# Normalise, quantise, 1x1 convolution: another order of a chunk's runs in the first pass

## The chip, the cores and the metric

The kernel runs on one core of a Trainium2 chip. The time is the device time of one execution in microseconds. Before the change it is 1858.06 us, the median of three runs (1855.08 to 1858.2).

## The reference

The input x has the shape (16, 64, 256, 256), float32, 268 MB. The output has the same shape.

```python
g = x.reshape(16, 32, 2, 256, 256)               # 32 groups of 2 channels in each image
gn = (g - mean(g)) / sqrt(var(g) + 1e-5)         # over one group's 2 * 65536 values
xc = clip(gn, -8, 8)
s = max(max(abs(xc)), 1e-8) / 127                # one scale over the whole tensor
xq = clip(round(xc / s), -127, 127) * s
sw = max(mean(abs(w)) per output channel, 1e-8)
wq = clip(round(w / sw), -1, 1) * sw
out = x + conv1x1(xq, wq)
```

The scale s needs the largest normalised value of the whole tensor, so x has to be read once for the statistics and once again for the output.

## The kernel before, in words

All of x is seen as runs of 4096 values, 16 KB each, and as 128 blocks of 128 runs, 2 MB each. There are 16 tiles, one for each image, of 8 such blocks.

There are two ways of putting 128 runs on 128 partitions. `x_rows[t, c]` gives partition p the run 8p + c of tile t, so that neighbouring partitions hold runs 128 KB apart in HBM. The second pass needs this one, since there a partition is half a channel and TensorE multiplies over channels. `x_chunks[k]` gives partition p the run p of the contiguous 2 MB block k. The first pass uses it for tiles 1 to 15, since for the statistics any order will do, as long as it is known which partition belongs to which group. A group is 32 consecutive runs, so a chunk holds 4 groups, and in it partitions 0 to 31 are one group (`BLOCK1 = 32`).

**First pass.** SyncE issues all loads in order: 8 pieces of tile 0 by `x_rows` (lines 223 and 225), of which 6 stay in SBUF for the second pass, then 120 chunks (line 231) into a ring of 6 slots (`RING1`). Before it issues the load of a slot that has been used, it waits until VectorE is done with the slot. For each chunk GpSimd adds parts of it together, 3 instructions of 512 columns (line 298). TensorE multiplies 2 other parts of the chunk (line 636) and these 3 sums (line 640), 512 columns each, in float32; the profile counts each of them as two matmuls, so 4 and 6 for a chunk. The matrix is `neg_mean1`, 128 x 128, which has -1/131072 where the row's partition and the column's partition hold the same group. So every partition gets a part of its group's negative mean. ScalarE sums that up (line 315) and squares the chunk with it as bias, in place, with the sum of squares (line 322). VectorE takes the largest square (line 493). Eight times, ScalarE and VectorE do a piece of the kept tile in between (lines 341 and 503).

At the pass's end TensorE multiplies the sums of squares with `neg_mean1` again for the variances, and the largest value over all partitions gives the scale. Later, `pick`, another 128 x 128 matrix, brings each chunk's four groups' statistics from one partition of each group to the partitions of the second pass. `pick` is copied from `heads1`, a [128, 4] table that is 1 at partition 32 j for group j.

**Second pass.** For each half of a piece, ScalarE scales to int16 (line 428), VectorE clips (line 591), TensorE multiplies with the ternary weights (line 674), VectorE adds x (line 597), and ScalarE's queue stores. Loads go by `x_rows` (line 248) into slots that stores have freed. Its loads for tile 0's last pieces and tile 1 are issued as soon as the first pass frees slots.

The small tables come from GpSimd at the start (lines 265 to 285): `own_chunk`, `in_block1` (a [128, 4] table, 1 where partition p lies in block j of 32), `in_block2`, `heads1`, two identities. VectorE widens them to `pick`, `neg_mean1` and `neg_mean2` (lines 451 to 460) before it waits for the weights.

Of the kernel before, what the change touches and what calls it, by code (L numbers as in the profile page):

```python
# [5 lines left out]
ALU = mybir.AluOpType  # L6
ACT = mybir.ActivationFunctionType
AX_X = mybir.AxisListType.X
F32 = mybir.dt.float32
BF16 = mybir.dt.bfloat16  # L10
I16 = mybir.dt.int16

P = 128
COLS = 4096
# [20 lines left out]
def preact_quant_conv_kernel(nc: bass.Bass, x: bass.AP, weight: bass.AP, out: bass.AP):  # L35
# [8 lines left out]
    group_size = C // GROUPS_NORM * PIX  # L44
# [13 lines left out]
    GC = P // (group_size // COLS)  # L58
    BLOCK1 = P // GC
    BLOCK2 = BLOCK1 // TC  # L60
    OWN = P // TC
    assert GC == 4 and BLOCK1 == 32 and BLOCK2 == 4 and OWN == GC * BLOCK2
    assert PRE + TURNS * TURN == N1 and KEPT_PARTS * PIECE == KEPT * COLS and len(FIRST_PIECES) + TURNS - 1 == KEPT_PARTS
    assert TC < EARLY <= 2 * TC and TC == RING2 and REST <= RING1

    flat = x.rearrange("b c h w -> (b c h w)")
    x_chunks = flat.rearrange("(k p f) -> k p f", p=P, f=COLS)
    x_rows = flat.rearrange("(t p c f) -> t c p f", p=P, c=TC, f=COLS)
    out_rows = out.rearrange("b c h w -> (b c h w)").rearrange("(t p c f) -> t c p f", p=P, c=TC, f=COLS)
    w_rows = weight.rearrange("o i a b -> o (i a b)")  # L70
# [1 line left out]
    with ExitStack() as ctx:  # L72
        def sb(name, shape, dt=F32):
            return ctx.enter_context(nc.sbuf_tensor(name, shape, dt))

        def sem(name):
            return ctx.enter_context(nc.semaphore(name))
# [8 lines left out]
        ints = levels[:, :, :].bitcast(BF16)  # L86
        shared = levels[:, :, :].rearrange("p h f -> p (h f)").bitcast(F32)
        folded = [shared[:, n * BANK:(n + 1) * BANK] for n in range(PIECES)]
# [25 lines left out]
        ident = sb("ident", [P, P])  # L114
        neg_mean1 = sb("neg_mean1", [P, P])
        neg_mean2 = sb("neg_mean2", [P, P])
        pick = sb("pick", [P, P])
        own_chunk = sb("own_chunk", [P, TC])
# [3 lines left out]
        def small(cols):  # L122
            taken[0] += cols
            assert taken[0] <= HALF
            return shared[:, taken[0] - cols:taken[0]]
# [3 lines left out]
        w_half = small(C // 2).bitcast(BF16)  # L129
        w_tern = small(P // 2).bitcast(BF16)  # L130
        ident_bf = small(P // 2).bitcast(BF16)
        in_block1 = small(P // BLOCK1)
        in_block2 = small(P // BLOCK2)
        heads1 = small(P // BLOCK1)
        parity = small(2)

        product = ctx.enter_context(nc.psum_tensor("product", [P, 2, HALF], F32))
        banks = product[:, :, :].rearrange("p h (b n) -> p (h b) n", n=BANK)
# [10 lines left out]
        filled = sem("filled")  # L149
        masked = sem("masked")  # L150
        masks_ready = sem("masks_ready")
        ident_ready = sem("ident_ready")
        matrices_ready = sem("matrices_ready")
# [41 lines left out]
        def slot1(i):  # L195
            return (i + SHIFT) % RING1

        def loads1(i, t):
            first = [k for k in range(RING1) if slot1(k) == slot1(i)][0]
            return t * (16 * TURN // RING1) + 16 * ((i - first) // RING1 + 1)  # L200
# [62 lines left out]
        @block.gpsimd  # L263
        def _(pool):
            pool.memset(own_chunk[:, :], 1.0).then_inc(filled, 1)
            pool.memset(in_block1, 1.0).then_inc(filled, 1)
            pool.memset(in_block2, 1.0).then_inc(filled, 1)
            pool.memset(heads1, 0.0).then_inc(filled, 1)
            pool.memset(ident[:, :], 0.0).then_inc(filled, 1)
            pool.memset(ident_bf, 0.0).then_inc(filled, 1)  # L270
            pool.memset(eps[:, :], GN_EPS).then_inc(filled, 1)
            pool.wait_ge(filled, 7)

            for m, width, n in ((ident[:, :], 1, P), (ident_bf, 1, P), (heads1, BLOCK1, P // BLOCK1)):
                pool.affine_select(out=m, in_=m, compare_op=ALU.not_equal, fill=1.0, base=0,
                                   pattern=[[-width, n]], channel_multiplier=1).then_inc(ident_ready, 1)
            tables = [(own_chunk[:, :], OWN), (in_block1, BLOCK1), (in_block2, BLOCK2)]
            for table, width in tables:
                pool.affine_select(out=table, in_=table, compare_op=ALU.is_ge, fill=0.0, base=0,
                                   pattern=[[-width, P // width]], channel_multiplier=1).then_inc(masked, 1)  # L280
            pool.wait_ge(masked, 3)
            for table, width in tables:
                pool.affine_select(out=table, in_=table, compare_op=ALU.is_ge, fill=0.0, base=width - 1,
                                   pattern=[[width, P // width]], channel_multiplier=-1).then_inc(masks_ready, 1)

            def fold(g, t):
                i = REST + g
                chunk = ring[:, slot1(i), :]
                pool.wait_ge(grouped[slot1(i)], loads1(i, t))
                for n in range(PIECES):  # L290
                    if isinstance(t, int) and t == 0 and g == 0:
                        pool.wait_ge(first_summed, 1)
                    elif n + 1 < PIECES:
                        pool.wait_ge(piece_summed, t * (TURN * (PIECES - 1)) + ((g - 1) * (PIECES - 1) + n + 1))
                    else:
                        pool.wait_ge(part_made, t * TURN + g)
                    a = PLAIN + n * BANK
                    pool.tensor_tensor(folded[n], chunk[:, a:a + BANK], chunk[:, a + FOLD:a + FOLD + BANK],  # L298
                                       ALU.add).then_inc(x_folded, 1)

            for g in range(PRE):
                fold(g, 0)
            with pool.Fori(0, TURNS) as t:
                for g in range(PRE, PRE + TURN):
                    fold(g, t)

        @block.scalar
        def _(act):
# [39 lines left out]
                nc.scalar.activation(var_eps[:, first:first + cols], var_ps[:, first:first + cols], ACT.Identity,  # L348
                                     scale=-1.0, bias=eps[:, :]).then_inc(var_kept, 1)

            act.wait_ge(filled, 7)
            nc.scalar.activation(amax[:, 7:8], eps[:, :], ACT.Sqrt)
            for i in range(REST):
                squares_of_rest(i)
# [87 lines left out]
        def _(dve):  # L442
            steps = [0]

            def then(instruction):
                steps[0] += 1
                instruction.then_inc(vec_step, 1)
                dve.wait_ge(vec_step, steps[0])
# [4 lines left out]
                                    .broadcast_to([P, TC, GC, BLOCK2]),  # L453
                                    1.0, None, ALU.mult).then_inc(matrices_ready, 1)
            then(nc.vector.tensor_reduce(parity, ident[:, :].rearrange("p (i h) -> p h i", h=2), AX_X, ALU.add))
            dve.wait_ge(masks_ready, 3)
            for m, table, width in ((neg_mean1, in_block1, BLOCK1), (neg_mean2, in_block2, BLOCK2)):
                nc.vector.tensor_scalar(m[:, :].rearrange("p (q e) -> p q e", e=width),
                                        table.rearrange("p (q e) -> p q e", e=1).broadcast_to([P, P // width, width]),
                                        -1.0 / group_size, None, ALU.mult).then_inc(matrices_ready, 1)  # L460

            dve.wait_ge(w_loaded, 32)
            then(nc.vector.tensor_reduce(w_small[:, 0:1], w_dup, AX_X, ALU.add, apply_absolute_value=True))
            then(nc.vector.tensor_scalar(w_small[:, 1:2], w_small[:, 0:1], 1.0 / C, QUANT_EPS, ALU.mult, ALU.max))
# [12 lines left out]
            for c in range(TC):  # L477
# [3 lines left out]
                else:  # L481
# [3 lines left out]
                                                    ALU.add, ALU.add, accum_out=first_sums[:, c:c + 1]))  # L485
            nc.vector.tensor_reduce(first_sum[:, :], first_sums[:, :], AX_X, ALU.add).then_inc(first_summed, 1)  # L486
            dve.wait_ge(first_mean_made, 1)
            nc.vector.tensor_copy(group_stats[:, 0, 0:1], first_mean_ps).then_inc(first_mean_kept, 1)  # L488

            def maxima(g, t):  # L490
                k = t * TURN + g
                dve.wait_ge(squared, k + (REST + 1))
                nc.vector.tensor_reduce(square_maxs[:, bass.ds(k + 1, 1)], ring[:, slot1(REST + g), :], AX_X,  # L493
                                        ALU.max).then_inc(maxed, 1)

            def maxima_of_rest(i):
                dve.wait_ge(squared, i + 1)
                nc.vector.tensor_reduce(first_sq_maxs[:, i:i + 1], ring[:, slot1(i), :], AX_X,
                                        ALU.max).then_inc(maxed, 1)

            def maxima_of_kept(j):
                dve.wait_ge(kept_squared, j + 1)
                nc.vector.tensor_reduce(first_sq_maxs[:, bass.ds(j + REST, 1)], kept_squares, AX_X,  # L503
                                        ALU.max).then_inc(kept_maxed, 1)
# [214 lines left out]
```

## Time and profile before

| | |
|---|---|
| median of three runs | 1858.06 us |
| the profiled execution | 1858.08 us |
| its span | 1856.3 us |
| VectorE busy | 1337.8 us, 72% |
| ScalarE busy | 1096.5 us, 59% |
| TensorE busy | 1057.3 us, 57% |
| GpSimd busy | 451.3 us, 24% |
| read from HBM, written to it | 524.32 MB, 268.44 MB |
| mean rate over the span | 427 GB/s |

A profile is one execution. The span goes from the first to the last instruction. Busy times are added up over the instructions of an engine. The first pass lasts from 0 to about 645 us, the second from there to the end.

### The profile page before, as it was taken

The numbers are of one execution on the slowest core, as the hardware profiler recorded it, in microseconds if no ns is written. First come the engines' busy times: TensorE is split into PE (matmuls) and PEld (weight loads), VectorE is DVE, ScalarE is ACT, GpSimd is POOL, SyncE is SP. The second block draws the span as 40 slices with busy tenths as digits, with TensorE's granted clock in tenths as the row PEclk, the third lists the DMA queues.
The fourth block names the chain that finished last, engine by engine and source line by source line (L and its number), as shares of the span: only waits on it lengthen the run. The fifth ranks groups of instructions, "written<-read, shape, count | busy, mean of one in ns | idle before, by whom it ended". The sixth has DMA issues, their size and how long they took to land.

```text
span 1856.3 us, 10200 instructions
## 1 busy us (share of the span) xinstructions
PE 1057.3 (57%) x2222; PEld 314.2 (17%) x2239; DVE 1337.8 (72%) x707; ACT 1096.5 (59%) x797; POOL 451.3 (24%) x380
## 2 busy tenths in 40 slices
PE   0999999999999756433343334333433343334332
PEld 0333333333333211100000000000000000000000
DVE  4899999999999999755565556655655565556554
ACT  0999999999999777534344434443444344434442
POOL 0777777777777500000000000000000000000000
PEclk9999999999999955555555555555555555555555
DMA  9999999999999999999999999999999999999998
GB/s 407 429 428 428 429 429 427 428 429 429 429 429 427 428 416 430 431 429 431 431 430 432 431 430 431 432 430 432 431 430 433 430 431 431 430 431 432 430 431 352
DMA packets 54892, 792.90 MB, mean 427 GB/s; under 512 B 6241, under 2 KB 6241, under 8 KB 6241
## 3 DMA queue, kind: packets, MB, share of 16 engines
q1 hardware_dynamic: 36000, 524.30, 66.3%
q10 hardware_dynamic: 18880, 268.48, 33.8%
q8 instruction: 4, 0.07, 0.0%
q14 instruction: 8, 0.06, 0.0%
HBM read 524.32 MB, written 268.44 MB: 427 GB/s over the span
## 4 chain that ended last, share of the span: by engine, by line
DMA 66%; DVE 16%; issue 6%; ACT 4%; POOL 3%; another core or an unknown queue 2%; PE 2%; SPq 0%; DVEq 0%; ACTq 0%; POOLq 0%
DMA out_dram<-ring 36%; DMA ring<-in_x_dram 31%; DVE square_maxs L493 6%; DVE ring L597 6%; POOL levels L298 3%; ACT levels L428 2%; PE product L640 1%; DVE first_sq_maxs L503 1%; DVE levels L591 1%; ACT ring L322 1%; ACT product L315 0%; PE product L636 0%; ACT product L341 0%; SPq L223 0%
## 5 line engine op out<-in xcount | busy, mean ns | idle before, releaser
L674 PE MATMUL product<-levels,w_lhsT 128*128 128x512 bf16 x1007 | 478.4, 626 | 705.2 <-DVE levels L591 701.9
L428 ACT ACTIVATE levels<-ring,tile_affine 128x2048 int16<-128x2048 f32 x240 | 490.2, 2087 | 586.6 <-DMA ring<-in_x_dram 573.9
L597 DVE SCALAR_TENSOR_TENSOR ring<-product,out_scale,ring 128x2048 f32<-128x2048 f32 (+1 forms) x258 | 600.2, 2327 | 0.1
L493 DVE TENSOR_REDUCE square_maxs<-ring 128x4096 f32 (+1 forms) x119 | 524.5, 4418 | 27.7 <-ACT ring L322 23.4
L298 POOL TENSOR_TENSOR levels<-ring 128x512 f32<-128x512 f32 x360 | 448.9, 1275 | 183.1 <-DMA ring<-in_x_dram 180.4
L591 DVE TENSOR_SCALAR levels<-levels 128x2048 bf16<-128x2048 int16 (+1 forms) x258 | 176.1, 683 | 439.7 <-ACT levels L428 437.6
L322 ACT ACTIVATE ring<-ring,group_stats 128x4096 f32<-128x4096 f32 x119 | 441.5, 3710 | 12.5
L640 PE MATMUL product<-levels,neg_mean 128*128 128x512 f32 x720 | 364.8, 617 | 12.2
L674 PEld LDWEIGHTS product<-levels,w_lhsT 128*128 128x128 bf16 x1024 | 110.3, 130 | 1072.5 <-DVE levels L591 818.3
L636 PE MATMUL product<-ring,neg_mean 128*128 128x512 f32 x480 | 236.7, 616 | 3.3 <-DMA ring<-in_x_dram 3.2
L640 PEld LDWEIGHTS product<-levels,neg_mean 128*128 128x128 f32 x720 | 118.7, 189 | 239.3 <-POOL levels L298 205.6
L636 PEld LDWEIGHTS product<-ring,neg_mean 128*128 128x128 f32 x480 | 82.1, 190 | 148.6 <-issue 127.9
L315 ACT ACTIVATE product<-product 128x512 f32<-128x512 f32 x120 | 69.5, 579 | 18.3 <-PE product L640 18.0
L421 ACT ACTIVATE tile_affine<-act_affine 128x2 f32 (+1 forms) x30 | 6.1, 204 | 51.4 <-DVE ring L597 51.4
L406 ACT ACTIVATE levels<-ring,act_affine 128x2048 int16<-128x2048 f32 x14 | 29.2, 2090 | 12.4 <-DVE ring L597 6.8
L335 ACT ACTIVATE ring<-ring,group_stats 128x4096 f32<-128x4096 f32 x2 | 7.4, 3700 | 42.7 <-DVE group_stats L488 42.7
L484 DVE SCALAR_TENSOR_TENSOR product<-ring 128x2048 f32<-128x2048 f32 x8 | 18.4, 2298 | 12.4 <-DMA ring<-in_x_dram 12.3
L503 DVE TENSOR_REDUCE first_sq_maxs<-product 128x3072 f32 x8 | 26.8, 3348 | 0.0
L315 ACT ACTIVATION_READ_ACCUMULATOR product<-product (+1 forms) x120 | 22.5, 188 | 0.0
L341 ACT ACTIVATE product<-ring,group_stats 128x3072 f32 x8 | 22.4, 2806 | 0.0
L322 ACT ACTIVATION_READ_ACCUMULATOR ring<-ring,group_stats (+1 forms) x119 | 22.1, 186 | 0.0
L644 PE MATMUL product<-first_sum,neg_mean 128*128 128x1 f32 x2 | 0.6, 362 | 31.8 <-DVE first_sum L486 31.8
(83 smaller groups left out, 51.9 us busy)
## 6 DMA issues: line engine op xcount, KB each, us to landing
ring<-in_x_dram SPq DMA_DIRECT2D x250, 2048.0 KB, 16.2
out_dram<-ring ACTq DMA_DIRECT2D x126, 2048.0 KB, 43.5
out_dram<-ring ACTq DMA_DIRECT2D x4, 1024.0 KB, 7.2
levels<-in_L_conv_weight_dram ACTq DMA_DIRECT2D x2, 16.0 KB, 8.9
```

What stands on the lines that cost most here:

```text
L298: pool.tensor_tensor(folded[n], chunk[:, a:a + BANK], chunk[:, a + FOLD:a + FOLD + BANK], ALU.add).then_inc(x_folded, 1)
L315: nc.scalar.activation(parts_ps[g % 2], parts_ps[g % 2], ACT.Copy, accum_out=group_stats[:, 0, bass.ds(k + 1, 1)]).then_inc(mean_kept, 1)
L322: nc.scalar.activation(chunk, chunk, ACT.Square, bias=group_stats[:, 0, bass.ds(k + 1, 1)], accum_out=square_sums[:, bass.ds(k + 1, 1)]).t ...
L406: nc.scalar.activation(levels[:, h, :], halves[:, 2 * s + h, :], ACT.Identity, bias=act_affine[:, 1, 0:1], scale=act_affine[:, 0, 0:1]).th ...
L428: nc.scalar.activation(levels[:, h, :], halves[:, 2 * s + h, :], ACT.Identity, bias=tile_affine[:, a, 1, :], scale=tile_affine[:, a, 0, :] ...
L493: nc.vector.tensor_reduce(square_maxs[:, bass.ds(k + 1, 1)], ring[:, slot1(REST + g), :], AX_X, ALU.max).then_inc(maxed, 1)
L503: nc.vector.tensor_reduce(first_sq_maxs[:, bass.ds(j + REST, 1)], kept_squares, AX_X, ALU.max).then_inc(kept_maxed, 1)
L591: nc.vector.tensor_scalar(ints[:, h, at], levels[:, h, at], QMAX, -QMAX, ALU.min, ALU.max).then_inc(clip_done, 1)
L597: nc.vector.scalar_tensor_tensor(part, product[:, h, at], out_scale[:, :], part, ALU.mult, ALU.add).then_inc(combined, 1)
L636: pe.matmul(parts_ps[g % 2], neg_mean1[:, :], ring[:, slot1(i), n * BANK:(n + 1) * BANK], start=(n == 0), stop=False)
L640: pe.matmul(parts_ps[g % 2], neg_mean1[:, :], folded[n], start=False, stop=(n + 1 == PIECES)).then_inc(piece_summed if n + 1 < PIECES else ...
L674: mm = pe.matmul(product[:, h, n * BANK:(n + 1) * BANK], w_lhsT[:, :], ints[:, h, n * BANK:(n + 1) * BANK], start=True, stop=True)
```

## The change

In `x_chunks` the 128 runs of a chunk are counted as 8 times 16, and the 16 is put first: partition p = 8 j + q gets the run 16 q + j. So partitions 0 to 7 get the runs 0, 16, 32, ..., 112, partitions 8 to 15 get 1, 17, 33, ..., and so on. Run r belongs to group r / 32, so now partition p belongs to group (p mod 8) / 2: partitions 0 and 1 of each eight are the first group, 2 and 3 the second (`SPAN = 2`). The tables follow. `in_block1` goes, with its memset and its two selects on GpSimd. `in_group`, [128, 4], comes from a VectorE reduction of the identity, and `neg_mean1` is widened from it. `heads1` is 1 at partition 2 j for group j.

```diff
+AX_XY = mybir.AxisListType.XY
+    SPAN = 8 // GC
     flat = x.rearrange("b c h w -> (b c h w)")
-    x_chunks = flat.rearrange("(k p f) -> k p f", p=P, f=COLS)
+    x_chunks = flat.rearrange("(k q j f) -> k j q f", q=8, j=P // 8, f=COLS)
...
-        in_block1 = small(P // BLOCK1)
+        in_group = small(GC)
-        heads1 = small(P // BLOCK1)
+        heads1 = small(GC)
...
-            pool.memset(in_block1, 1.0).then_inc(filled, 1)
-            pool.wait_ge(filled, 7)
+            pool.wait_ge(filled, 6)
-            for m, width, n in ((ident[:, :], 1, P), (ident_bf, 1, P), (heads1, BLOCK1, P // BLOCK1)):
+            for m, width, n in ((ident[:, :], 1, P), (ident_bf, 1, P), (heads1, SPAN, GC)):
-            tables = [(own_chunk[:, :], OWN), (in_block1, BLOCK1), (in_block2, BLOCK2)]
+            tables = [(own_chunk[:, :], OWN), (in_block2, BLOCK2)]
-            pool.wait_ge(masked, 3)
+            pool.wait_ge(masked, 2)
...
-            act.wait_ge(filled, 7)
+            act.wait_ge(filled, 6)
...
-            dve.wait_ge(masks_ready, 3)
-            for m, table, width in ((neg_mean1, in_block1, BLOCK1), (neg_mean2, in_block2, BLOCK2)):
-                nc.vector.tensor_scalar(m[:, :].rearrange("p (q e) -> p q e", e=width),
-                                        table.rearrange("p (q e) -> p q e", e=1).broadcast_to([P, P // width, width]),
-                                        -1.0 / group_size, None, ALU.mult).then_inc(matrices_ready, 1)
+            dve.wait_ge(masks_ready, 2)
+            then(nc.vector.tensor_reduce(in_group, ident[:, :].rearrange("p (j g e) -> p g j e", g=GC, e=SPAN),
+                                         AX_XY, ALU.add))
+            nc.vector.tensor_scalar(neg_mean1[:, :].rearrange("p (j g e) -> p j g e", g=GC, e=SPAN),
+                                    in_group.rearrange("p (j g e) -> p j g e", j=1, e=1)
+                                    .broadcast_to([P, P // 8, GC, SPAN]),
+                                    -1.0 / group_size, None, ALU.mult).then_inc(matrices_ready, 1)
+            nc.vector.tensor_scalar(neg_mean2[:, :].rearrange("p (q e) -> p q e", e=BLOCK2),
+                                    in_block2.rearrange("p (q e) -> p q e", e=1).broadcast_to([P, P // BLOCK2, BLOCK2]),
+                                    -1.0 / group_size, None, ALU.mult).then_inc(matrices_ready, 1)
```

## Rows read from the trace of the kernel before

**Rows 1.** The page: span, busy time, and the slices (tenths; GB/s).
```profile
span 1856.3 us, 10200 instructions
PE 1057.3 (57%) x2222; PEld 314.2 (17%) x2239; DVE 1337.8 (72%) x707; ACT 1096.5 (59%) x797; POOL 451.3 (24%) x380
DVE  4899999999999999755565556655655565556554
DMA  9999999999999999999999999999999999999998
```
**Rows 2.** DMA view, 15 to 44 us, then 44 to 600 us: totals; load queue's share.
```profile
DMA packets 853, 12.40 MB, mean 428 GB/s; under 512 B 96, under 2 KB 96, under 8 KB 96
q1 hardware_dynamic: 853, 12.40, 100.3%
...
DMA packets 16354, 238.16 MB, mean 428 GB/s; under 512 B 1817, under 2 KB 1817, under 8 KB 1817
q1 hardware_dynamic: 16349, 238.10, 100.6%
```
**Rows 3.** Timeline of VectorE, first tile: start, duration, instruction, idle time before.
```profile
23.21 2.30 DVE L484 SCALAR_TENSOR_TENSOR product<-ring 128x2048 f32<-128x2048 f32 x1 [2.11 <-DMA ring<-in_x_dram]
...
28.12 2.30 DVE L484 SCALAR_TENSOR_TENSOR product<-ring 128x2048 f32<-128x2048 f32 x1 [2.56 <-DMA ring<-in_x_dram]
...
42.80 2.30 DVE L484 SCALAR_TENSOR_TENSOR product<-ring 128x2048 f32<-128x2048 f32 x1 [2.54 <-DMA ring<-in_x_dram]
```
**Rows 4.** Timeline of GpSimd: its three adds of a chunk, four of 120 chunks.
```profile
67.26 3.74 POOL L298 TENSOR_TENSOR levels<-ring 128x512 f32<-128x512 f32 x3 [1.15 <-DMA ring<-in_x_dram]
...
107.54 3.75 POOL L298 TENSOR_TENSOR levels<-ring 128x512 f32<-128x512 f32 x3 [1.23 <-DMA ring<-in_x_dram]
...
176.06 3.74 POOL L298 TENSOR_TENSOR levels<-ring 128x512 f32<-128x512 f32 x3 [1.16 <-DMA ring<-in_x_dram]
...
631.62 3.74 POOL L298 TENSOR_TENSOR levels<-ring 128x512 f32<-128x512 f32 x3 [1.16 <-DMA ring<-in_x_dram]
```
**Rows 5.** The page's costliest groups: busy us, mean ns of one | idle before.
```profile
L493 DVE TENSOR_REDUCE square_maxs<-ring 128x4096 f32 (+1 forms) x119 | 524.5, 4418 | 27.7 <-ACT ring L322 23.4
L298 POOL TENSOR_TENSOR levels<-ring 128x512 f32<-128x512 f32 x360 | 448.9, 1275 | 183.1 <-DMA ring<-in_x_dram 180.4
L322 ACT ACTIVATE ring<-ring,group_stats 128x4096 f32<-128x4096 f32 x119 | 441.5, 3710 | 12.5
L315 ACT ACTIVATE product<-product 128x512 f32<-128x512 f32 x120 | 69.5, 579 | 18.3 <-PE product L640 18.0
L503 DVE TENSOR_REDUCE first_sq_maxs<-product 128x3072 f32 x8 | 26.8, 3348 | 0.0
L315 ACT ACTIVATION_READ_ACCUMULATOR product<-product (+1 forms) x120 | 22.5, 188 | 0.0
L322 ACT ACTIVATION_READ_ACCUMULATOR ring<-ring,group_stats (+1 forms) x119 | 22.1, 186 | 0.0
```
**Rows 6.** Line 231: issue in ns (min/median/max), landing; and SyncE's waits (us, times, longest).
```profile
L231 SPq DMA_DIRECT2D ring<-in_x_dram x120: 327/333/4233, 4.9 to 619.7; - x120
DMA to landing us min/median/max: 11.2/14.6/48.9
...
SPq L231 <- DVE square_maxs L493: 495.1, 114, 8.4
```
**Rows 7.** Windows: busy us (count) of each engine, TensorE's granted clock, DMA share, GB/s.
```profile
200.00:400.00 200.00, 195.58 (x410) 67.41 (x408) 191.46 (x45) 191.19 (x171) 153.29 (x123) 1.00 1.01 428
600.00:680.00 80.00, 54.29 (x117) 17.25 (x117) 74.09 (x58) 62.24 (x54) 27.11 (x22) 0.78 1.01 420
1000.00:1400.00 400.00, 153.27 (x323) 35.47 (x328) 237.81 (x165) 169.29 (x92) 0.00 (x0) 0.50 1.01 431
```
**Rows 8.** Timeline of TensorE: a chunk's first four matmuls, at the start and later.
```profile
47.66 3.78 PE L636 MATMUL product<-ring,neg_mean 128*128 128x512 f32 x4 [1.66 <-DMA ring<-in_x_dram]
...
54.95 1.88 PE L636 MATMUL product<-ring,neg_mean 128*128 128x512 f32 x4
```
**Rows 9.** Timeline of the start: the small tables, and the waits for the weights.
```profile
2.37 0.38 POOL L279 TENSOR_SCALAR_AFFINE_SELECT levels<-levels 128x4 f32<-128x4 f32 x2
2.46 0.28 DVE L455 TENSOR_REDUCE levels<-ident 128x2 f32<-128x128 f32 x1
2.97 0.35 POOL L283 TENSOR_SCALAR_AFFINE_SELECT levels<-levels 128x4 f32<-128x4 f32 x2
3.43 0.36 DVE L458 TENSOR_SCALAR neg_mean<-levels 128x128 f32<-128x128 f32 x2 [0.69 <-POOL levels L283]
11.52 0.22 DVE L463 TENSOR_REDUCE w_small<-levels 128x1 f32<-128x64 f32 x1 [7.73 <-DMA levels<-in_L_conv_weight_dram]
13.38 0.27 PE L628 MATMUL product<-levels 128*128 128x128 bf16 x1 [13.38 <-DVE levels L469]
```

## The prediction

> **What bounds the kernel now.** I read the page's slices first [rows 1]: the 16 transfer engines are busy in every slice while no compute engine is, so transfers set the time. Then the DMA view of two stretches with loads alone [rows 2]. From 15 to 44 us the eight pieces of tile 0 arrive, in which partition p's run lies 128 KB behind that of p-1; from 44 to 600 us the chunks arrive, in which it lies 16 KB behind. Both move 428 GB/s, with the engines' share at 100.3 and 100.6%. The timelines give the same pace by the clock: VectorE, waiting for tile 0's pieces, starts at 23.21, 28.12, 33.02, 37.91 and 42.80, so (42.80 - 23.21) / 4 = 4.898 us a transfer of 2 MB [rows 3]. GpSimd, waiting for chunks, starts at 107.54 and, 14 chunks on, at 176.06: 4.894 us [rows 4]. Over the whole pass, from its fifth chunk at 67.26 to the 120th at 631.62, it is 564.36 / 115 = 4.907; the 0.013 over the quiet pace, single late arrivals, makes 115 x 0.013 = 1.5 us.
>
> Compute stands just below that pace. A chunk costs ScalarE 3.710 + 0.186 + 0.579 + 0.188 = 4.66 us, VectorE 4.418 plus its share of the kept tile, 26.8 / 120 = 0.22, together 4.64, and GpSimd 3 x 1.275 = 3.83 [rows 5]. SyncE waits for a freed slot (495.1 us) and still issues far ahead: a load lands 14.6 us after its issue, three transfers of 4.9 [rows 6]. So a slower load is paid in full, a faster one is taken up to 4.66.
>
> **The change part by part.** Nothing in the second pass is touched: its loads (line 248) and stores keep their shape. What changes runs 120 times, at line 231.
>
> *The bytes and the count.* Each transfer is still 2 MB in 128 runs of 16 KB. SyncE's issue takes 0.333 us [rows 6]. A third dimension in the source could make it dearer; even at the longest issue of that line, 4.233, it would stay under 4.895 a chunk, and the 14.6 us between issue and landing hide it. Cost 0, bounds 0 and 0.
>
> *The order in which HBM is read.* The two orders of [rows 2] differ by a factor of 8 in the distance of neighbouring runs and agree in pace to (4.898 - 4.894) / 4.894 = 0.1%. So the order of the reads alone is worth about 0. From below, the best pace that the trace has is 431 GB/s (1000 to 1400 us, loads and stores mixed) against 428 [rows 7]: 120 x 4.895 x (1 - 428/431) = 4.1 us gained. From above, the slowest stretch of some length is 420 GB/s (600 to 680 us): 120 x 4.895 x (428/420 - 1) = 11.2 us lost.
>
> *Which partitions an engine fills.* This is the term that decides. Before, source and destination both count 128 rows. After, the source counts 16 blocks of 8 rows, and the destination still counts 128 partitions. [...] The trace does not show how the engines share the partitions now. [...] Bounds: 0 if they don't meet; if they meet for all eight runs, the pace goes from 4.895 to 9.79 and the pass gets 120 x 4.895 = 587.4 us longer. [...] So I go near the upper end and let one run of the eight pass alone, at the crossings between the two halves of an engine's share: 120 x 4.895 x 7/8 = 514 us, 9.18 us a chunk.
>
> [...]
>
> *What covers are gone.* None on the path: at 9.18 us a chunk ScalarE's 4.66 and VectorE's 4.64 are half busy. What could be late next is TensorE, if its clock falls with its load. At the clock of the pass's steady state a chunk's first four matmuls take 1.88 us, the very first four, after the idle stretch, took 3.78 [rows 8]. Ten at that pace are 9.45 us: about a transfer's 9.18, so at worst 120 x 0.27 = 32 us more, and nothing at 9.79. In the second pass the granted clock is 0.50 with TensorE 38% busy [rows 7]; the first pass could go the same way. I take nothing for it in the sum and leave it to the range.
>
> *The tables.* GpSimd loses one memset and two affine selects, each about 0.19 us (0.38 and 0.35 for the two small ones [rows 9]). VectorE gains one reduction of ident, like the one that takes 0.28 us, and its dependent wait of some 0.05. neg_mean1 is then ready at about 4.1 in place of 3.8 us. VectorE next waits 7.73 us for the weights and TensorE waits until 13.38 for them [rows 9], so this costs 0; without that cover 0.3 us. The matmuls with neg_mean1, 512 columns each, keep size and number; only the places of its nonzero entries move, and `pick` reads another four partitions. Cost 0.
>
> *The sum.* The profiled execution took 1858.08 us, of which the span is 1856.3; the median of the three runs is 1858.06, so no correction. 1858 + 514 = 2372 us.
>
> **The rivals.**
> - *A, the forecast: pairs meet in SBUF.* For it: the loads stand at one fixed pace in two read orders, so the limit is not where HBM is read but in how the engines carry it, and the change alters exactly that; the engines have no slack. Against it: the trace never shows two engines meeting. 2372 us; its own range 2150 (half of the runs meet: 1858 + 294) to 2450 (all of them: 2445). Chance 0.55.
> - *B, the order is indifferent and the engines don't meet.* For it: [rows 2 to 4], the same pace to 0.1% in both orders. 1858 us, less perhaps the 1.5 us of late arrivals: 1857. Chance 0.28.
> - *C, faster: neighbouring reads help.* Then the pace rises towards 431 GB/s: 1858.1 - 4.1 = 1854.0. Compute would allow it, at 4.66 against 4.86. Against it: a factor of 8 in distance bought nothing. Its 4.1 us is just over the 3.7 below; I count all its chance, 0.12, as faster, since run-to-run differences (1855.08 to 1858.2 among the three) can push it, and B too, that way.
> - *D, slower by the reads alone.* [...] At the 420 GB/s of [rows 7] it is 1858 + 11.2 = 1869. It becomes the bound as soon as a load takes more than 4.9 us, since loads alone set the pace. Chance 0.05. [...]
>
> **How the numbers follow.** What this kernel's measurement can tell from no change is about 0.2%, 3.7 us. Slower is A and D: 0.60. Same is B: 0.28. Faster is C: 0.12. The cases lie on both sides of a wide gap. The time is A's, 2372, with its own range 2150 to 2450; the range over all reaches from there down to B: 1855 to 2450. C and the rest of A are left out, below 0.2 together.
>
> **What would show it.** A: in the first-pass stretch the GB/s fall from 428 to between 215 and 300 with the engines' share still at 100%, GpSimd's starts lie 8 to 9.8 us apart, VectorE's and ScalarE's busy shares halve, and the second pass stays at 431 with the first tile's pieces still 4.9 apart. B: starts 4.9 apart everywhere and the span within 4 us. C: 4.86 apart. D: 5.0 apart. The tables are right if VectorE's wait for the weights shrinks by 0.3 us and the first piece is taken at the same time. [...]

## The result, and the profile after

The changed kernel takes 2426.61 us, the median of six runs (2385.19 to 2442.58), against 1857.99 us before: 2426.61 / 1857.99 = 1.306. The ratio of the two fastest runs alone is 1.2885 (95% interval 1.2857 to 1.2913); the other four are over 1.5% above the fastest at the same granted clock (0.678 and 0.679 against 0.676 and 0.677), so the spread belongs to the changed kernel itself. The profiled execution took 2385.19 us and was the fastest of the six, so what it shows is the mildest case.

The page after; the slices answer to [rows 1]. The last line, from the view of line 234, answers to the issue of line 231 in [rows 6].

```profile
span 2383.5 us, 10215 instructions
PE 1189.2 (50%) x2239; PEld 377.7 (16%) x2239; DVE 1337.7 (56%) x708; ACT 1101.6 (46%) x797; POOL 448.8 (19%) x377
PEclk9878888888888888888755555555555555555555
DMA  9999999999999999999999999999999999999998
GB/s 348 214 215 219 227 228 228 227 228 228 228 229 229 228 229 228 228 228 229 339 428 430 430 431 431 431 431 431 431 431 431 431 432 431 431 431 431 432 431 364
...
L234 SPq DMA_DIRECT2D ring<-in_x_dram x120: 536/544/4232, 5.0 to 1118.5; - x120
```

The transfer engines are busy in every slice, as before, but up to about 1160 us they move half as much. From there on the second pass runs at its old 431 GB/s. VectorE's busy time is the same 1337.7 us: no compute was added.

The DMA view of 70 to 140 us and of 300 to 1100 us, against [rows 2]:

```profile
DMA packets 1033, 14.93 MB, mean 213 GB/s; under 512 B 122, under 2 KB 122, under 8 KB 122
q1 hardware_dynamic: 1033, 14.93, 100.5%
...
DMA packets 12538, 182.61 MB, mean 228 GB/s; under 512 B 1393, under 2 KB 1393, under 8 KB 1393
q1 hardware_dynamic: 12538, 182.61, 100.6%
```

The engines' share is 100.5% at 213 GB/s, and 100.6% at 228, as it was at 428. So here the busy share says nothing of how fast the packets move.

The timeline of VectorE for tile 0's pieces, against [rows 3], and that of GpSimd for the chunks, against [rows 4]. The first GpSimd line is the kernel before's first chunk, all the others are the changed kernel's:

```profile
23.14 2.30 DVE L492 SCALAR_TENSOR_TENSOR product<-ring 128x2048 f32<-128x2048 f32 x1 [2.12 <-DMA ring<-in_x_dram]
28.04 2.30 DVE L492 SCALAR_TENSOR_TENSOR product<-ring 128x2048 f32<-128x2048 f32 x1 [2.53 <-DMA ring<-in_x_dram]
...
47.69 3.73 POOL L298 TENSOR_TENSOR levels<-ring 128x512 f32<-128x512 f32 x3 [44.37 <-DMA ring<-in_x_dram]
...
53.13 3.73 POOL L300 TENSOR_TENSOR levels<-ring 128x512 f32<-128x512 f32 x3 [50.13 <-DMA ring<-in_x_dram]
62.95 3.73 POOL L300 TENSOR_TENSOR levels<-ring 128x512 f32<-128x512 f32 x3 [6.08 <-DMA ring<-in_x_dram]
72.77 3.72 POOL L300 TENSOR_TENSOR levels<-ring 128x512 f32<-128x512 f32 x3 [6.09 <-DMA ring<-in_x_dram]
...
141.51 3.72 POOL L300 TENSOR_TENSOR levels<-ring 128x512 f32<-128x512 f32 x3 [6.09 <-DMA ring<-in_x_dram]
152.01 3.71 POOL L300 TENSOR_TENSOR levels<-ring 128x512 f32<-128x512 f32 x3 [6.78 <-DMA ring<-in_x_dram]
...
248.00 3.72 POOL L300 TENSOR_TENSOR levels<-ring 128x512 f32<-128x512 f32 x3 [5.82 <-DMA ring<-in_x_dram]
257.24 3.73 POOL L300 TENSOR_TENSOR levels<-ring 128x512 f32<-128x512 f32 x3 [5.52 <-DMA ring<-in_x_dram]
...
1158.60 3.73 POOL L300 TENSOR_TENSOR levels<-ring 128x512 f32<-128x512 f32 x3 [5.72 <-DMA ring<-in_x_dram]
```

Tile 0, whose transfers are unchanged, still comes at 4.90 us a piece. The chunks come at 9.82 (62.95 to 141.51 is eight of them), 0.3% over twice the 4.895 of before (9.79). At 152.01 one comes late, after 10.50, and from then on they come faster: 9.54 around 240 us, and (1158.60 - 257.24) / 98 = 9.20 for the rest. The first chunk is taken at 53.13 in place of 47.69 us, and the 119 steps behind it take 1105.47 in place of 583.93 us (47.69 to 631.62): 5.4 + 521.5 = 527 us, which is the whole difference of the spans (2383.5 - 1856.3).

Windows, against the first of [rows 7]: TensorE's granted clock goes to 0.85 in the first pass, and VectorE and ScalarE are busy half the time, 99.30 and 97.47 of 200 us. The columns are those of [rows 7].

```profile
200.00:400.00 200.00, 128.78 (x220) 48.25 (x220) 99.30 (x24) 97.47 (x88) 81.90 (x66) 0.85 1.01 226
```

### The profile page after: what moved, and what is told of

It reads as the page before. It is cut to its first block, busy times and chain, and to the rows that moved or that the text cites. A ratio compares the mean times of both kernels' runs of the same rounds, so it can differ in the third digit from the quotient of the medians.

```text
span 2383.5 us, 10215 instructions
## 1 busy us (share of the span) xinstructions
PE 1189.2 (50%) x2239; PEld 377.7 (16%) x2239; DVE 1337.7 (56%) x708; ACT 1101.6 (46%) x797; POOL 448.8 (19%) x377
## 4 chain that ended last, share of the span: by engine, by line
DMA 75%; DVE 10%; PE 4%; issue 4%; ACT 3%; another core or an unknown queue 2%; POOL 1%; SPq 0%; ACTq 0%; DVEq 0%; POOLq 0%
DMA ring<-in_x_dram 47%; DMA out_dram<-ring 28%; DVE ring L605 5%; DVE square_maxs L501 4%; PE product L648 2%; PE product L644 2%; ACT levels L430 1%; DVE levels L599 1%; POOL levels L300 1%; ACT product L317 1%; ACT ring L324 1%; DVE first_sq_maxs L506 0%; ACT ring L331 0%; ACT ring L337 0%
## 5 line engine op out<-in xcount | busy, mean ns | idle before, releaser
L682 PE MATMUL product<-levels,w_lhsT 128*128 128x512 bf16 x1024 | 483.4, 627 | 700.0 <-DVE levels L599 700.0
L644 PE MATMUL product<-ring,neg_mean 128*128 128x512 f32 x480 | 341.5, 851 | 410.1 <-DMA ring<-in_x_dram 410.1
L648 PE MATMUL product<-levels,neg_mean 128*128 128x512 f32 x720 | 381.9, 660 | 4.5
L644 PEld LDWEIGHTS product<-ring,neg_mean 128*128 128x128 f32 x480 | 108.5, 250 | 592.7 <-issue 466.6
L648 PEld LDWEIGHTS product<-levels,neg_mean 128*128 128x128 f32 x720 | 155.7, 226 | 257.9 <-issue 137.3
```

The costliest lines, as they stand in the source:

```text
L644: pe.matmul(parts_ps[g % 2], neg_mean1[:, :], ring[:, slot1(i), n * BANK:(n + 1) * BANK], start=(n == 0), stop=False)
L648: pe.matmul(parts_ps[g % 2], neg_mean1[:, :], folded[n], start=False, stop=(n + 1 == PIECES)).then_inc(piece_summed if n + 1 < PIECES else ...
L682: mm = pe.matmul(product[:, h, n * BANK:(n + 1) * BANK], w_lhsT[:, :], ints[:, h, n * BANK:(n + 1) * BANK], start=True, stop=True)
```

## The experiments

In all of them the second pass is as it was.

**e1_32x4: the same nearness of the reads, in blocks of four rows.** Neighbouring blocks read runs 16 KB apart here too, as in the change, but in 32 blocks of 4 rows. Within a block the rows lie 512 KB apart, where the change has 256 KB.

```diff
-    SPAN = 8 // GC
+    SPAN = 4 // GC
-    x_chunks = flat.rearrange("(k q j f) -> k j q f", q=8, j=P // 8, f=COLS)
+    x_chunks = flat.rearrange("(k q j f) -> k j q f", q=4, j=P // 4, f=COLS)
```

Expected: 

> The chunk's source counts 32 blocks of 4 rows in place of 16 of 8: partition p = 4 j + q gets run 32 q + j, so neighbouring blocks still read runs 16 KB apart; the tables follow (SPAN = 1). Theory A (two engines meet in SBUF because an engine gets 8 neighbouring partitions): blocks of 4 can be dealt so that none meet; chunks 4.90 us apart, time about 1858 (within 4). Rival R (reading runs 16 KB apart is what is slow in HBM): chunks 9.2 apart as in the changed kernel, about 2400. Rival D (the third dimension of the source is dear): also about 2400.

Measured: 1858.15 us (11 runs), ratio 1.000, interval 0.9991 to 1.0009. Issues, two chunks of GpSimd's timeline, and the DMA view of 44 to 600 us:

```profile
L234 SPq DMA_DIRECT2D ring<-in_x_dram x120: 534/538/4233, 4.9 to 619.7; - x120
...
62.11 3.75 POOL L300 TENSOR_TENSOR levels<-ring 128x512 f32<-128x512 f32 x3 [0.94 <-DMA ring<-in_x_dram]
67.00 3.75 POOL L300 TENSOR_TENSOR levels<-ring 128x512 f32<-128x512 f32 x3 [1.14 <-DMA ring<-in_x_dram]
...
DMA packets 16356, 238.17 MB, mean 428 GB/s; under 512 B 1818, under 2 KB 1818, under 8 KB 1818
```

A source of three dimensions costs 0.54 us to issue in place of 0.33, and nothing in time. Blocks whose first runs lie 16 KB apart cost nothing either, and bring nothing: 428 GB/s, as in [rows 2]. So both rivals of the expectation fall: R, that the reads' order is slow, and D, that the third dimension is. The prediction's rival C, that neighbouring reads help, finds no support either.

**e2_run_on: blocks of eight, each block's rows contiguous in HBM.** The group tables stay as in the changed kernel, so the means are taken over the wrong groups; size and number of the transfers, and the work on each chunk, are the same.

```diff
-    x_chunks = flat.rearrange("(k q j f) -> k j q f", q=8, j=P // 8, f=COLS)
+    x_pairs = flat.rearrange("(k j h q f) -> k h j q f", j=P // 8, h=2, q=8, f=COLS)
-                sp.dma_start(ring[:, slot1(i), :], x_chunks[t * TURN + (TC + g)]).then_inc(grouped[slot1(i)], 16)
+                sp.dma_start(ring[:, slot1(i), :], x_pairs[t * (TURN // 2) + (TC + g) // 2, g % 2]).then_inc(grouped[slot1(i)], 16)
```

Expected: 

> 16 blocks of 8 rows as in the changed kernel, but the 8 rows of a block are contiguous in HBM (128 KB) and the blocks 256 KB apart; two such transfers cover 4 MB. The means are taken over the wrong groups. Theory A (destination): as slow as the changed kernel, chunks 9.2 to 9.8 us apart, 2385 to 2445. Rival R (the order of the reads): back to 4.90, about 1858. Rival D: slow, as A.

Measured: 2424.52 us (2416.69 to 2427.45), ratio 1.3056 (1.3036 to 1.3076). Two chunks from GpSimd's timeline:

```profile
62.60 3.72 POOL L300 TENSOR_TENSOR levels<-ring 128x512 f32<-128x512 f32 x3 [6.10 <-DMA ring<-in_x_dram]
72.43 3.72 POOL L300 TENSOR_TENSOR levels<-ring 128x512 f32<-128x512 f32 x3 [6.12 <-DMA ring<-in_x_dram]
```

9.83 us a chunk with a quite different read order. With e1 this splits the change's two sides: in these runs, what is slow goes with the 16 blocks of eight partitions and not with where the runs lie in HBM.

**e5_halves: the kernel before, each chunk (and the last two pieces of tile 0) as two DMAs of 64 partitions, 1 MB each.**

```diff
-            return t * (16 * TURN // RING1) + 16 * ((i - first) // RING1 + 1)
+            return t * (32 * TURN // RING1) + 32 * ((i - first) // RING1 + 1)
...
+            def in_halves(s, rows):
+                for at in (slice(0, P // 2), slice(P // 2, P)):
+                    sp.dma_start(ring[at, s, :], rows[at, :]).then_inc(grouped[s], 16)
+
...
-                sp.dma_start(ring[:, slot1(i), :], x_chunks[t * TURN + (TC + g)]).then_inc(grouped[slot1(i)], 16)
+                in_halves(slot1(i), x_chunks[t * TURN + (TC + g)])
```

Expected: 

> The kernel before with its own order of the runs, but each chunk (and the last two pieces of tile 0) loaded by two DMAs, partitions 0 to 63 and 64 to 127, 1 MB each. The rows are contiguous in HBM in both. Theory A, made general (what counts is which partitions the 16 engines fill at one time, not the shape of the source): with 64 partitions two engines share a place again, and in step they go at half pace: chunks 9.2 to 9.8 us apart, 2385 to 2450. Rival (only the 16 x 8 shape is dear): 4.9 apart and about 1858.

Measured: 2447.17 us (2438.98 to 2451.32), ratio 1.3161 (1.313 to 1.3193), 9.82 us a chunk at first and 9.72 later. Two chunks from GpSimd's timeline:

```profile
72.42 3.72 POOL L302 TENSOR_TENSOR levels<-ring 128x512 f32<-128x512 f32 x3 [6.09 <-DMA ring<-in_x_dram]
82.25 3.72 POOL L302 TENSOR_TENSOR levels<-ring 128x512 f32<-128x512 f32 x3 [6.10 <-DMA ring<-in_x_dram]
```

Source and read order are those of before and the blocks are gone, yet it is slower than the change. So the shape of the source is not what counts. That the spread of the engines over the partitions at one time is what counts is theory A's reading; the trace shows neither which engine carries a run nor to which partition. The run also has twice as many DMAs. That alone can hardly be it: eight small extra DMAs cost the kernel before 6.7 us in all (e6_before_late4, below), under 0.9 us each, and here a chunk has one more and takes 4.9 us longer. Loads of half the size that are spread otherwise were not run.

**e3: some engines set back against the others, by extra runs ahead of all loads.** If it is engines in step that hinder each other, as theory A has it, setting some of them back should bring the speed back with the chunks' transfers unchanged. n loads of 12 partitions and n of 4, one 16 KB run to a partition, were put ahead of all loads of the changed kernel. The 128 runs of a chunk are 8 for each of the 16 engines on average, called a share here, so a run takes 4.895 / 8 = 0.612 us at the pace of before. An "offset of n runs" stands for the n extra loads of each size. That they fall on some of the engines only, and set these n runs back against the ones that they would meet, is the author's assumption: no trace numbers the engines.

```diff
+            ahead = x_rows[0, 0]
+            for engines in (12, 4):
+                first = 0 if engines == 12 else 1
+                for n in range(4):
+                    sp.dma_start(ring[first:first + 9 * engines - 8:9, n, :],
+                                 ahead[0:engines, :]).then_inc(late[0 if engines == 12 else 1], 16)
             for c in range(KEPT):
                 sp.dma_start(ring[:, RING1 + c, :], x_rows[0, c]).then_inc(kept_loaded[c], 16)
...
+            for done in late:
+                sp.wait_ge(done, 16 * 4)
             for g in range(PRE):
                 load1(g, 0)
```

In e3_late2 both 4s, of the range and of the wait, are 2.

Expected of 4: 

> [...] Theory A with an offset that lasts: the pairs never meet, chunks near 4.9 us apart, time near 1858 plus about 5 for the extra runs; if the offset is lost on the way, it returns to 9.2 to 9.8. Rivals R and D: nothing but the extra runs, 2390 to 2450.

Expected of 2: 

> [...] Theory A: in each half share of 4 runs 2 meet, so 2 x (8 - 2) = 12 run times of 0.612 us, 7.34 a chunk, time 1858 + 120 x 2.45 = 2152. Rivals R and D: 2390 to 2450.

Measured: 2301.34 us (2283.3 to 2357.41) for 4 and 2408.23 us (2351.84 to 2431.09) for 2. The first chunks come 9.7 and 9.77 apart. Inconclusive: SyncE needs 5.80 us to issue the eight extra DMAs, as its timeline shows, and the first piece of tile 0 is issued behind them, at 6.66 us. From 2.5 to 7.5 us the transfer engines are busy 54% of the time, the mean of all 16. The author's reading is that most of the offset was spent in that idle time. With 4 the gain came later: the pace is still 9.62 at the 21st chunk and then falls to 8.1 within some 40 more. Only this run is clearly below the changed kernel.

```profile
0.81 5.80 SPq L230 DMA_DIRECT2D ring<-in_x_dram  x8
6.66 3.08 SPq L233 DMA_DIRECT2D ring<-in_x_dram  x6
```

**e4 and e6: the same with the extra runs behind two pieces of tile 0,** (`if c == 2:` ahead of the loop above), so that two loads of 2 MB are issued before them and the engines stay busy (101% from 13 to 23 us in e4_late4, against the 54% of e3_late4); 2, 3, 4 or 8 extra loads of 12 partitions, and as many of 4.

Expected of 4: 

> As e3_late4, but the extra runs stand behind the first two pieces of tile 0, so that all engines have work queued when they come and the offset is not spent in waiting (in e3 the engines without extra runs found nothing issued yet). Theory A with an offset that lasts: the paired engines are 4 runs apart when the chunks begin; the first chunks come 4.9 to 6 us apart in place of 9.8, and the pace holds until something shifts an engine; time 1865 to 2150. If A is wrong and the reads' order is what is slow: 9.2 to 9.8 from the first chunk, 2390 to 2450.

Expected of 2: 

> The same with 2 extra runs and 2 more, also behind the first two pieces of tile 0. Theory A: 2 of 4 runs meet, 12 run times of 0.612 us: the first chunks 7.3 us apart, time about 2150 if it lasts. Otherwise 9.2 to 9.8 and 2390 to 2450.

Expected of 8: 

> As e4_late4 with 8 extra runs and 8 more. [...] Theory A: the offset of 4 helped because it put them in opposite halves; at 8 they meet as at 0, first chunks 9.4 to 9.8 apart, time 2250 to 2450. Rival S: any large offset spreads the load, or the extra runs themselves help: as e4_late4 or better, below 2000.

Expected of 3: 

> As e4_late4 with 3 extra runs and 3 more. The offset of 2 gave 9.4 us a chunk where plain sharing would give 7.3, so the gain isn't in proportion to the offset. If it is all or nothing near 4: about 9.0 at first, 2200 to 2350. If it is in proportion beyond 2: (8 - 3) x 2 x 0.612 = 6.1 us at first, 2000 to 2150.

Expected of 4 on the kernel before: 

> The kernel before with the extra runs of e4_late4: a control of what they cost and do by themselves. If engines never meet there, an offset changes nothing but its own 8 runs of 0.612 us: 1858 + 5 = 1863, chunks 4.90 apart. If offsets disturb the loads in some other way, more.

| runs of offset | median us (range) | us a chunk at first, profiled run |
|---|---|---|
| none (the change) | 2426.6 (2385.2 to 2442.6) | 9.82 |
| 2 | 2296.0 (2257.9 to 2378.8) | 9.38 |
| 3 | 2071.5 (2067.0 to 2285.5) | 7.13 |
| 4 | 1942.0 (1925.1 to 2009.3) | 5.13 |
| 8 | 2439.9 (2437.1 to 2442.3) | 9.67 |
| 4, on the kernel before | 1865.2 (1863.3 to 1867.8) | 4.89 |

GpSimd's timeline, first with an offset of 4 runs, then with 3, then with 8 (two chunks of each):

```profile
87.23 3.74 POOL L309 TENSOR_TENSOR levels<-ring 128x512 f32<-128x512 f32 x3 [1.39 <-DMA ring<-in_x_dram]
92.36 3.75 POOL L309 TENSOR_TENSOR levels<-ring 128x512 f32<-128x512 f32 x3 [1.39 <-DMA ring<-in_x_dram]
```
```profile
88.78 3.73 POOL L309 TENSOR_TENSOR levels<-ring 128x512 f32<-128x512 f32 x3 [3.39 <-DMA ring<-in_x_dram]
95.91 3.74 POOL L309 TENSOR_TENSOR levels<-ring 128x512 f32<-128x512 f32 x3 [3.40 <-DMA ring<-in_x_dram]
```
```profile
83.95 3.72 POOL L309 TENSOR_TENSOR levels<-ring 128x512 f32<-128x512 f32 x3 [5.95 <-DMA ring<-in_x_dram]
93.62 3.73 POOL L309 TENSOR_TENSOR levels<-ring 128x512 f32<-128x512 f32 x3 [5.95 <-DMA ring<-in_x_dram]
```

The slices of the offset of 4, whose profiled run is the slowest of its five (2009.3 us):

```profile
GB/s 356 387 385 341 345 350 344 346 344 345 341 343 340 337 335 334 402 426 430 430 432 430 432 431 431 432 430 433 429 432 431 431 431 430 433 430 432 431 431 365
```

This is the strongest evidence that the pace does not hang on the transfers' shape alone. Between 0, 4 and 8 the 120 chunk transfers are the same, in source, destination and order; only extra runs of 16 KB came ahead, and SyncE waits for them before the first chunk. With 4, 484 of the 569 us come back; with 8, none. Rival S of the expectation, that any large offset helps, falls with the 8. That 8 is as slow as 0, at 9.67 against 9.82 us, fits an effect that repeats after a share of 8 runs; a second repeat was not run. That engines in step hinder each other is how theory A explains it; no trace shows two engines doing so, nor an engine's share in halves, of which the expectations speak. On the kernel before the same extra runs cost 6.7 us (1865.16 against 1858.42) and leave the chunks at 4.89.

The size between 0 and 4 was not as expected: 2 runs gave 9.38 where the expectations' sum gives 7.34, and 3 gave 7.13 where it gives 6.12. That sum lets engines n runs apart meet for 4 - n runs of every 4, which is the author's estimate and is borne out by neither. Why is open. Nor does the profile of the offset of 4 keep its 5.13: after its first ten chunks it takes 5.4 to 6.4 us, later 6.0 to 6.3, which are the 345 GB/s of its slices.

## Why the prediction was right

**The reads' order is worth nothing.** Right: e1 measures it at 0.0% (-0.1 to +0.1), e2 shows the slowness with another order, and e5 with the order of before.

**The term that decides.** Right in size and sign: the pace begins at 9.82, the upper bound of 9.79 to within 0.3% (213 GB/s, just under the 215 to 300 that were given as the sign). The 587.4 and the 514 us are worked out from engines that meet in pairs, and no run shows this, nor that an engine takes 8 neighbouring partitions: the trace names no engine and no partition. What the runs show in its place is on what the pace hangs. It halves in blocks of eight partitions with either order of the reads (9.82, and 9.83 in e2) and in loads of 64 partitions (9.82 in e5), it does not in blocks of four (e1, 428 GB/s), and extra runs ahead of the same chunks bring it to 5.13 (4 of them) or leave it at 9.67 (8).

**The size.** I took 9.18 us a chunk, from one run in eight passing alone, and 2372 us; the profiled run has 9.20 over most of the pass and 2385. No run shows a run that passes alone, and at the start the chunks come at the full 9.82. The pace falls in two steps, behind the late chunk at 152.01 and again at 248.00, where it goes from 9.54 to 9.24. That engines are shifted against each other there is how I read it. e4_late4 shows that runs ahead of the chunks can change the pace, and no trace shows a shift. How far it falls differs from run to run: (2426.6 - 1858.0) / 120 + 4.9 = 9.64 for the median, 9.77 for the slowest, 2442.6. So 7/8 was a lucky value for the profiled run and 10% too little for the median's added time (514 against 569).

**That one pace holds for all 120 chunks** was wrong. The sum takes 9.18 us for each of them. The slow pace holds for nine chunks or more, but apart from the pass's last chunks no profile returns to it once it has left: e3_late4 goes from 9.6 to 8.1 and stays there, e4_late4 stays between 6.0 and 6.3 for over 90 chunks (rising slowly), and e6_late3 goes from 7.1 to 5.2 within 60 chunks and then, at 490.30 us, to 6.7. So the pace of the start lasts for a time, and in no profile does anything restore it. The number near the upper bound was near by other means.

**The covers.** Right: the issue grew from 0.333 to 0.544 us and was hidden, as e1 shows at an issue time of 0.538 us (1858.15 us in all). The tables, on VectorE's timeline:

```profile
3.11 0.28 DVE L460 TENSOR_REDUCE levels<-ident 128x4 f32<-128x128 f32 x1 [0.41 <-POOL levels L285]
3.57 0.22 DVE L466 TENSOR_SCALAR neg_mean<-levels 128x128 f32<-128x128 f32 x1
11.45 0.22 DVE L471 TENSOR_REDUCE w_small<-levels 128x1 f32<-128x64 f32 x1 [7.66 <-DMA levels<-in_L_conv_weight_dram]
```

The new reduction takes 0.28 us as taken, but GpSimd is ready 0.3 us sooner, so the matrices are there at 3.79 us as before [rows 9], and the wait for the weights is 7.66 us in place of 7.73, not 0.3 less. TensorE's clock fell to 0.85, not to 0.50, and TensorE still waited for the transfers: 410.1 us before line 644's matmuls.

**The second pass** is at 431 GB/s, as said.

## What to carry to other kernels

The access pattern of a load can decide its pace at the same bytes and the same count of runs. Here 2 MB loads whose DRAM side counts 128 rows or 32 blocks of 4 rows moved 428 GB/s, and those of 16 blocks of 8 rows 213 to 228, with the engines still shown as 100% busy; 64 blocks were not run. Cutting a load into two halves of 64 partitions cost as much (e5). Two read orders that already showed the same pace were a fair warning that a third would win nothing.

## What the runs showed of the hardware that was not expected

- Loads of unchanged shape ran at 9.82 us for 2 MB in the changed kernel and at 5.13 in e4_late4, where only extra runs came ahead of them. A slow pace can hold for long (9.60 for over 90 chunks in e6_late8); the fast one held for six chunks in e4_late4 (5.1) and for ten in e6_late3 (5.2).
- The gain is not in proportion to the extra runs: 0, 2, 3 and 4 runs of offset give 9.82, 9.38, 7.13 and 5.13 us.
- The spread from run to run grew with the change: 57 us among six runs of the change, against 3 among those of the kernel before.
- One chunk is late near the same place of the pass in several profiles: the tenth in the kernel before (6.08 us), e1 (6.21), e2 (10.80) and e5 (10.83), the eleventh in the changed kernel (10.50), so by 0.7 to 1.3 us. The DMA view shows what stands next to it. For 44 to 1100 us of the changed kernel it counts, beside the loads:

```profile
q8 instruction: 2, 0.03, 0.0%
q14 instruction: 3, 0.02, 0.0%
```

The same view of 148 to 150 us holds one of the two q8 packets, ahead of the late chunk at 152.01, and that of 246 to 248 us the other, where the pace goes from 9.54 to 9.24. In the kernel before and e1 one lies in 90 to 92 us (late chunk at 92.93 and 92.80), in e2 in 138 to 140 (142.21), in e5 in 148 to 150 (152.02). Such a packet takes 4.3% of 16 engines for 2 us in the changed kernel and 3.4% in the kernel before, which is 1.4 and 1.1 us of one engine, about as much as the chunk is late. So a packet of the queue that the view calls instruction, carried by one engine between its runs, is the likely cause of the late chunk, by the author's estimate from these times. In the kernel before such a chunk is about 1.2 us late (6.08 against 4.90); that the packet moves the pace in the changed kernel is not shown, and the jump of e6_late3 at 490.30 us has no such packet near it.
